# Copies, casts and half of a normalisation moved from VectorE to ScalarE in the opening of a two-part transformer kernel

## The edit

Work moved from VectorE to ScalarE: copying V's values of the opening into place, casting the identity and the masks to bf16, normalising batches 3 to 7 (on ScalarE in two passes: add the negated mean, then multiply by the inverse deviation; VectorE computes the negated mean), and copying the transposed q and k of steps 0 and 1 out of the banks. The sequences of GpSimd, TensorE, ScalarE and VectorE up to the first loop are new. The loops and the end stay.

New functions of ScalarE (VectorE's `a_values` and `masks` go; its one added line stands below them):

```diff
+            def a_values(first, last):
+                act.wait_ge(s_ones, 2)
+                for piece in range(2 if first == 0 else 3):
+                    act.wait_ge(s_ax[piece], 16)
+                for half in range(2):
+                    rows = slice(64 * half, 64 * half + 64)
+                    for s in range(2):
+                        done = nc.scalar.activation(
+                            a_v[rows, first:last, s, :, half, 0:A_DH],
+                            a_x[64 * s:64 * s + 64, first:last, 0, :].rearrange(
+                                "p b (a h d) -> p b a h d", h=2, d=A_DH)[:, :, :, half, :], ACT.Copy)
+                done.then_inc(s_av, 1)
+
+            def a_center(half):
+                act.wait_ge(s_aneg, half + 1)
+                for b in range(*A_GROUPS[half]):
+                    for i, src in enumerate((a_y[:, b, :], a_x[:, b, 1, :])):
+                        last = nc.scalar.activation(a_xn[:, b, i, :], src, ACT.Identity, bias=a_neg[:, b, i:i + 1])
+                last.then_inc(s_acen, 1)
+
+            def a_scale(half):
+                act.wait_ge(s_arstd, half + 1)
+                act.wait_ge(s_acen, 1)
+                for b in range(*A_GROUPS[half]):
+                    for i in range(2):
+                        last = nc.scalar.activation(a_xn[:, b, i, :], a_xn[:, b, i, :], ACT.Identity,
+                                                    scale=a_rstd[:, b, i:i + 1])
+                last.then_inc(s_axn, 1)
+
+            def masks():
+                act.wait_ge(s_const, 16 * CONST_DMAS)
+                act.wait_ge(s_tab, 16 * TAB_DMAS)
+                nc.scalar.activation(ident_bf[:, :], ident[:, :], ACT.Copy).then_inc(s_bf, 1)
+                for rows in (slice(0, 64), slice(64, P)):
+                    for q in range(2):
+                        nc.scalar.activation(mask_bf[rows, :, q, :], mask32[64 * q:64 * q + 64, :, :], ACT.Copy
+                                             ).then_inc(s_bf, 1)
+
+            def first_qT(n):
+                act.wait_ge(s_qT_ps[0], n + 1)
+                nc.scalar.activation(qT[0][:, :, :].rearrange("p a b -> p (a b)"), bank_t0[:, :], ACT.Copy
+                                     ).then_inc(s_qT[0], 1)
+
+            def first_kT(n, t):
+                act.wait_ge(s_kT_ps[t], n + 1)
+                if exists(n - 1):
+                    act.wait_ge(s_s_ps[1], n)
+                nc.scalar.activation(kT[:, :, P * t:P * t + P], bank_t1[:, :].rearrange("p (a b) -> p a b", a=BLOCKS),
+                                     ACT.Copy).then_inc(s_kT[t], 1)
+
...
+                nc.vector.tensor_scalar(a_neg[:, part, :], a_mv[:, part, :, 0], -1.0, None, ALU.mult).then_inc(s_aneg, 1)
```

GpSimd's sequence, and the beginning of TensorE's:

```diff
             a_spread(0)
             a_spread(1)
+            a_spread(2)
             rotary_tables(0)
-            a_spread(2)
             a_spread(3)
+            a_spread(4)
             rest_of_wqkv(0, 0)
+            a_spread(5)
+            a_power(0)
+            a_spread(6)
+            a_spread(7)
+            rotary_tables(1)
             rest_of_wqkv(0, 1)
-            a_spread(4)
-            a_spread(5)
-            rotary_tables(1)
-            a_spread(6)
-            a_power(0)
-            a_spread(7)
             rest_of_wqkv(0, 2)
             add_rotated(0, 0, 0)
             add_rotated(0, 0, 1)
-            add_rotated(0, 1, 0)
             inverse_norms(0, 0)
             normalize(0, 0, 0)
+            add_rotated(0, 1, 0)
+            add_rotated(0, 1, 1)
             normalize(0, 0, 1)
             inverse_norms(0, 1)
             normalize(0, 1, 0)
-            add_rotated(0, 1, 1)
             normalize(0, 1, 1)
             add_rotated(1, 0, 0)
             add_rotated(1, 0, 1)
-            a_power(1)
             inverse_norms(1, 0)
             normalize(1, 0, 0)
             normalize(1, 0, 1)
+            a_power(1)
+            add_rotated(1, 1, 0)
             rest_of_w1(0)
-            rest_of_w1(1)
-            add_rotated(1, 1, 0)
             add_rotated(1, 1, 1)
-            rest_of_wqkv(1, 0)
             inverse_norms(1, 1)
             add_rotated(2, 0, 0)
             normalize(1, 1, 0)
             normalize(1, 1, 1)
+            inverse_norms(2, 0)
             add_rotated(2, 0, 1)
-            inverse_norms(2, 0)
+            rest_of_w1(1)
+            rest_of_wqkv(1, 0)
...
-            keep_clock(4, bank_o)
             a_transpose(1)
             a_scores(0)
-            a_transpose(2)
+            keep_clock(4, bank_o)
             keep_clock(8, bank_o)
             a_scores(1)
-            a_transpose(3)
+            a_transpose(2)
             a_values(0)
             a_scores(2)
-            a_transpose(4)
+            a_transpose(3)
             a_values(1)
             a_scores(3)
-            a_transpose(5)
+            a_transpose(4)
             a_values(2)
             a_scores(4)
+            a_transpose(5)
+            a_scores(5)
             a_transpose(6)
             a_values(3)
-            a_scores(5)
             a_values(4)
             a_transpose(7)
             a_scores(6)
             a_values(5)
             a_scores(7)
-            a_values(6)
             transpose_h(0)
             project(0, 0, 0)
             project(0, 0, 1)
             project(0, 0, 2)
+            a_values(6)
+            project(0, 1, 2)
             project(0, 1, 0)
-            project(0, 1, 2)
             project(0, 1, 1)
             transpose_h(1)
             a_values(7)
             project(1, 0, 0)
+            transpose_q(0, 0)
+            project(1, 0, 2)
+            shift_of_biases()
+            transpose_k(0, 0)
             project(1, 0, 1)
-            project(1, 0, 2)
...
```

ScalarE's and VectorE's sequences:

```diff
             a_transposed(0)
+            a_values(0, A_PIECES[1][1])
             a_transposed(1)
+            a_values(*A_PIECES[2])
             a_exps(0)
             a_transposed(2)
-            a_transposed(3)
             a_copy(0)
             round_wqkv(0, 0)
             a_exps(1)
+            a_transposed(3)
             a_output(0)
-            a_transposed(4)
-            round_wqkv(0, 1)
             a_copy(1)
             a_exps(2)
             a_output(1)
+            a_transposed(4)
             a_copy(2)
+            a_exps(3)
+            a_output(2)
             a_transposed(5)
-            a_output(2)
-            a_exps(3)
-            round_wqkv(0, 2)
+            a_exps(4)
+            a_transposed(6)
             a_copy(3)
-            a_exps(4)
+            a_output(3)
+            round_wqkv(0, 1)
             a_copy(4)
-            a_transposed(6)
-            a_output(3)
             a_exps(5)
             a_output(4)
             a_transposed(7)
+            round_wqkv(0, 2)
             a_copy(5)
+            masks()
             a_exps(6)
+            round_hT(0)
+            round_wqkv(1, 0)
+            squares_of(0, 0, 0)
+            copy_v(0, 0)
+            squares_of(0, 0, 1)
             a_output(5)
             a_copy(6)
-            round_hT(0)
-            squares_of(0, 0, 0)
+            a_output(6)
             a_exps(7)
-            squares_of(0, 0, 1)
-            copy_v(0, 0)
-            a_output(6)
             copy_v(0, 1)
+            round_hT(1)
+            a_copy(7)
             squares_of(0, 1, 0)
-            round_hT(1)
             squares_of(0, 1, 1)
-            a_copy(7)
             a_output(7)
+            round_wqkv(1, 1)
+            scale_w1(0)
             copy_v(1, 0)
+            first_kT(0, 0)
+            first_qT(0)
+            scale_w1(1)
+            round_wqkv(1, 2)
             squares_of(1, 0, 0)
-            scale_w1(0)
-            scale_w1(1)
-            round_w1(0)
-            round_w1(1)
-            round_wqkv(1, 0)
             copy_v(1, 1)
             squares_of(1, 0, 1)
-            round_wqkv(1, 1)
+            first_kT(0, 1)
             exps(0, 0, 0)
+            round_w1(0)
+            exps(0, 0, 1)
+            copy_pT(0, 0, 0)
+            round_hT(2)
+            round_w1(1)
             copy_qT(0)
-            exps(0, 0, 1)
-            round_hT(2)
-            copy_pT(0, 0, 0)
             squares_of(1, 1, 0)
             copy_pT(0, 0, 1)
+            a_center(1)
             squares_of(1, 1, 1)
             exps(0, 1, 0)
             exps(0, 1, 1)
             squares_of(2, 0, 0)
+            first_kT(1, 0)
+            first_qT(1)
+            squares_of(2, 0, 1)
             copy_oT(0, 0)
-            round_wqkv(1, 2)
-            copy_v(2, 0)
-            squares_of(2, 0, 1)
+            a_scale(1)
+            exps(1, 0, 0)
             copy_pT(0, 1, 1)
-            exps(1, 0, 0)
+            squares_of(2, 1, 0)
             exps(1, 0, 1)
             copy_qT(1)
+            first_kT(1, 1)
+            squares_of(2, 1, 1)
+            copy_oT(0, 1)
             copy_pT(1, 0, 0)
-            squares_of(2, 1, 0)
-            copy_oT(0, 1)
-            squares_of(2, 1, 1)
+            copy_pT(1, 0, 1)
```

(97 more changed lines are left out.)

## The program it belongs to

```python
def reference(...):
    x = L0_attn_x                                   # (8, 256, 128) float32
    x = _layernorm(x + _L0_attn_ref(x), axis=-1)    # "opening": dilated attention
    x = _layernorm(x + _L0_ffn_ref(x, ...), axis=-1)
    return x

def _L0_attn_ref(x):       # 16 heads of 8, every second token, segments of 128 tokens, q = k = v = x
    ...
    scores = jnp.einsum('bsqhd,bskhd->bshqk', qh, qh) * scale
    attn = jax.nn.softmax(scores, axis=-1)
    seg_out = jnp.einsum('bshqk,bskhd->bsqhd', attn, qh)
    ...

def _layer(x, wqkv, qs, ksc, wo, lg, lb, w1, b1, w2, b2):   # run twice, DEPTH = 2
    h = shift_token(x)
    q, k, v = jnp.split(h @ wqkv, 3, axis=-1)               # 8 heads of 64
    q = l2norm(q) * qs
    k = l2norm(k) * ksc
    q, k = rotary_xpos(q, k)
    o = local_attention(q, k, v)                            # windows of 64, and the one before
    x = x + o @ wo
    h = layernorm(shift_token(x)) * lg + lb
    a, g = jnp.split(h @ w1 + b1, 2, axis=-1)
    return x + (a * jax.nn.gelu(g, approximate=False)) @ w2 + b2
```

## Where the time went without the edit

| | |
|---|---|
| time, median of 3 runs | 415.65 us (412.93 to 415.77) |
| the profiled execution's own time | 417.82 us |
| its span | 415.9 us |
| busy: TensorE / VectorE / ScalarE / GpSimd | 91% / 83% / 72% / 74% |
| chain that ended last, by engine | PE 54%, issue 13%, DVE 12%, POOL 10%, ACT 4%, DMA 4% |
| mean granted TensorE clock | 0.951 of full |

### Its profile

One profiled execution on the slowest core, in us unless ns is written; L12 is line 12 of the kernel. 1 busy time (PEld: TensorE's weight loads), 2 busy tenths in 40 slices (PEclk: granted clock), 3 DMA queues, 4 the chain that ended last, 5 costly groups with the idle time before them and its releaser, 6 DMA issues.

```text
span 415.9 us, 13243 instructions
## 1 busy us (share of the span) xinstructions
PE 377.8 (91%) x4450; PEld 317.2 (76%) x4450; DVE 345.6 (83%) x772; ACT 298.5 (72%) x909; POOL 307.1 (74%) x273
## 2 busy tenths in 40 slices
PE   7787779698999999999999999999999999999863
PEld 6665557577888888888787878788888888878753
DVE  3678599987898989898989898999999999985543
ACT  1763445868787878787878787878797979878610
POOL 4734279998787878786868696988898988895131
PEclk9786796999999999999999999999999999999886
DMA  5632020042111111111111113111212121112000
GB/s 169 221 74 47 0 77 2 8 97 84 51 46 50 44 50 44 50 44 50 44 50 44 50 44 124 44 55 44 63 44 63 44 63 45 53 35 65 20 16 16
DMA packets 25536, 23.29 MB, mean 56 GB/s; under 512 B 9595, under 2 KB 18469, under 8 KB 25509
## 3 DMA queue, kind: packets, MB, share of 16 engines
q1 hardware_dynamic: 25509, 22.93, 18.4%
HBM read 4.92 MB, written 1.05 MB: 14 GB/s over the span
## 4 chain that ended last, share of the span: by engine, by line
PE 54%; issue 13%; DVE 12%; POOL 10%; ACT 4%; DMA 4%; SPq 1%; DVEq 0%; POOLq 0%; ACTq 0%
PE banks L765 9%; PE banks L924 7%; PE banks L854 5%; PE banks L897 5%; PE banks L871 4%; PE banks L937 3%; DMA x_parts<-x_parts 3%; PE banks L830 2%; PE banks L785 2%; POOL rnorm L504 2%; PE banks L800 2%; PE banks L833 2%; PE banks L886 2%; PE banks L701 2%; DVE ss L1579 2%
## 5 line engine op out<-in xcount | busy, mean ns | idle before, releaser
L504 POOL TENSOR_TENSOR rnorm<-ssf,minus_half 128x16 f32<-128x16 f32 x32 | 93.3, 2916 | 18.4 <-DVE ssf L1584 18.4
L1209 ACT ACTIVATE probs<-banks,smin 128x128 f32<-128x128 f32 x256 | 90.8, 394 | 5.4 <-DVE smin L1591 5.4
L496 POOL TENSOR_TENSOR qrot<-rot_c,rot_s 128x512 f32<-128x512 f32 x32 | 40.8, 1276 | 30.6 <-DVE rot_s L1565 30.5
L1209 ACT ACTIVATION_READ_ACCUMULATOR probs<-banks,smin 128x1 f32 x256 | 60.4, 236 | 0.0
L765 PE MATMUL banks<-wqkv_hi,hT_hi 128*128 128x512 f32 (+1 forms) x96 | 43.3, 451 | 2.6 <-DVE hT_lo L1645 1.8
L1201 ACT ACTIVATE squares<-banks 128x512 f32<-128x512 f32 x64 | 37.1, 608 | 11.7 <-DVE rot_s L1565 11.6
L1562 DVE TENSOR_TENSOR rot_c<-banks,rot_tab 128x512 f32<-128x512 f32 x64 | 43.7, 684 | 1.7 <-PE banks L765 1.5
L854 PE MATMUL banks<-ident,probs 128*128 128x128 f32 x256 | 39.2, 283 | 5.8 <-ACT probs L1209 3.5
L1240 ACT ACTIVATE wqkv_sb<-banks,b_sb 114x256 f32<-114x256 f32 (+1 forms) x48 | 22.7, 474 | 29.3 <-PE banks L924 29.0
L1565 DVE TENSOR_TENSOR rot_s<-banks,rot_tab 128x512 f32<-128x512 f32 x64 | 43.6, 681 | 0.0
L871 PEld LDWEIGHTS banks<-V,probsT 128*64 128x64 f32 x512 | 32.9, 137 | 12.1 <-issue 10.1
(11 more groups left out here) (130 smaller groups left out, 1115.6 us busy)
## 6 DMA issues: line engine op xcount, KB each, us to landing
V<-V_next SPq DMA_DIRECT2D x32, 256.0 KB, 2.3
Vmix<-V_next SPq DMA_DIRECT2D x16, 128.0 KB, 2.4
Vmix<-V SPq DMA_DIRECT2D x16, 128.0 KB, 2.4
wqkv_sb<-in_L_ffn_wqkv_dram SPq DMA_DIRECT2D x2, 768.0 KB, 9.7
xs<-X SPq DMA_DIRECT2D x12, 128.0 KB, 2.0
out_dram<-wqkv_sb SPq DMA_DIRECT2D x8, 128.0 KB, 1.8
x_parts<-x_parts SPq DMA_DIRECT2D x16, 56.0 KB, 2.1
X<-in_L_ffn_w_dram SPq DMA_DIRECT2D x2, 341.0 KB, 7.4
```

What stands on the lines that cost most here:

```text
L496: nc.gpsimd.tensor_tensor((qrot, krot)[which][t][:, :], rot_c[t][:, which, :], rot_s[t][:, which, :], ALU.add).then_inc((s_qrot, s_krot)[w ...
L504: nc.gpsimd.tensor_tensor(rnorm[t][:, :], ssf[t][:, :], minus_half[:, :], ALU.pow).then_inc(s_rnorm[t], 1)
L1209: last = nc.scalar.activation(probs[t][:, h, :], bank_s[:, half, P * (h % 4):P * (h % 4) + P], ACT.Exp, bias=smin[t][:, h:h + 1], scale=-1 ...
```

## A guess before measuring

The prediction took GpSimd's chain of waits before the repeated batches to bound the kernel, so an earlier GpSimd start counts. Savings of 0.5, 1.1 and 1.3 us sum to 2.9 us, giving 412.7 us, range 408.5 to 416.5.

## On the chip

Run time went up by 1.2%.

| | median us | runs | ratio to before, 95% interval |
|---|---|---|---|
| before | 414.52 (412.93 to 415.77) | 4 | |
| after | 419.76 (418.04 to 420.70) | 4 | 1.0118 (1.0072 to 1.0163) |

The change makes the kernel 1.2% slower, 5.2 us. The profiled spans, 415.9 and 418.9 us, lie only 3.0 us apart, since the profiled execution of before took 417.82 us, more than its median; what follows therefore compares places inside the spans as well as medians.

The account below looks back on a forecast made before the run.

Parts of the forecast that it names:

- the sum: Up to the repeated batches: three savings of 0.5, 1.1 and 1.3 us make 2.9 us; nothing else is credited.
- The three terms: Opening and first steps: V's copies 0.5 us, rotary tables 1.1 us, inverse norm 1.3 us, all bringing GpSimd's rotated batches forward.
- Taking V's values off VectorE: Opening: the copies, 1.44 us between two softmax passes of VectorE, leave it; about 0.5 us of that is on the path.
- Putting the rotary tables behind the spread of batch 2: Opening: GpSimd no longer waits for rotary constants before that spread, so TensorE's wait for it goes, saving 1.1 us.
- Taking the inverse norm before the second tile's addition: GpSimd, idle 2.25 us for the second tile's rotation, takes the ready first inverse norm first, saving about 1.3 us.
- What counts is how early GpSimd starts: Before the repeated batches: GpSimd's start of its rotated batches, and whether it is ever held up, sets the end.
- That ScalarE's new load costs nothing: Around the exponentials: six transposed copies, about 0.6 us each, and twenty small passes on ScalarE have no net cost.
- The rival that the prediction gave: 65 to 95 us: ScalarE arrives last at the exponentials, new orders hold TensorE at the entry; about 419 us, slower-by-over-1% chance 0.11.

## Review

### Why the prediction was wrong

The prediction was 412.7 us with a range of 408.5 to 416.5; the kernel takes 419.76.

**The main cause** is TensorE's new order in the opening. The step that failed is the sum: it credited only what lets GpSimd start earlier, and put the new order of TensorE in the opening at nothing, without a reason ("Nothing else is credited, since GpSimd's work up to the repeated stretch is the same"). With that order alone put back and everything else left as changed the kernel took 414.88 us, 0.9984 of before (0.9952 to 1.0016), where the whole change took 1.0118. The last softmax of the opening then began at 38.98 us, against 44.19.

The order has two faults. The surer one: the scores of batch 5 were drawn ahead of the values of batch 3. They waited 2.46 us for VectorE, and transposes whose input had been ready since 24.45 us stood behind them in TensorE's fixed sequence until 28.28. With only these scores put back the kernel took 416.09 us, 1.0040 of before (1.0009 to 1.0070), clear of the whole change (1.0072 to 1.0163). The likely one: twelve idle multiplications (they compute nothing that is used and only keep TensorE busy) stand in one block between the first two scores, where eight had stood, and the four that had filled the wait between the first two transposes are gone. So TensorE came to the block slow: the first scores took 1.16 us, where with the four back in their place they took 0.69 us, and an idle pass took 0.21 us on average (4.99 us for 24), not 0.12 (1.95 us for 16). The second scores began at 13.2 us in place of 10.6. With only the four put back the kernel took 416.93 us, 1.0068 (1.0042 to 1.0094), which overlaps with the whole change, so what the block costs the kernel is not shown as surely as that it runs slow.

The profile's granted clock reads 1.00 in both kernels from 7 to 13 us, but 1.16 us is what the same scores take later where it reads 0.50, and 0.69 us where it reads 1.00: here the durations, not the reading, tell the level. The Trainium skill ("TensorE: Matmul & The Clock Gate", Part 1: The HAM clock gate) says that the lower clock is the default state and that activity releases it; by that the durations agree, and the reading of the granted clock does not.

**The three terms** held in part. Taking V's values off VectorE was to save 0.5 us: with TensorE's opening put back the second softmax began 0.5 us earlier than in before (11.38 against 11.87). Putting the rotary tables behind the spread of batch 2 was to save 1.1 us more: the third scores began 1.2 us earlier in all (14.40 against 15.62), not 1.6, and the first rotated addition of GpSimd 2.0 us earlier (47.46 against 49.48), in part because TensorE now does the values of batch 6 behind the first projections. Taking the inverse norm before the second tile's addition was to save 1.3 us of GpSimd's idle time: the idle time there fell from 2.25 to 1.35 us, so 0.9.

**"What counts is how early GpSimd starts", and that it is not held up afterwards,** failed as a second step. With TensorE's opening put back GpSimd started 2.0 us earlier than in before, but it came to its last rotated addition ahead of the repeated batches, with the same work done by then, at 98.54 us against 98.67. It had waited 4.9 us for VectorE on the way (1.35, 1.81, 1.17 and 0.54), against 2.25 in before, and its share of the chain of waits was 2%, against 10%. Two things made VectorE late. TensorE's new order behind the opening puts the values of batch 6 and V's projection between the first tile's projections and the second tile's q and k, so VectorE rotated that tile at 53.28 us, not at 52.92. And its sum of input and attention took 3.03 us, not 1.40. These two are read from the traces, and no run undid either. The entry into the repeated batches came 0.8 us earlier (105.02 against 105.83), and the time moved by nothing that can be measured.

**That ScalarE's new load costs nothing** is neither refuted nor shown. After the change ScalarE was full from 80 to 90 us, and its 3.02 us of adding the negated means lay in the chain of waits. But with TensorE's opening put back and that load in full, the stretch from the last rotation pass of step 1's first tile to the entry took 38.85 us (66.17 to 105.02), against 39.85 in before (65.98 to 105.83), so no loss shows there. With the normalising back on VectorE, at two places, the kernel took 422.56 and 430.88 us, because a rotation and the DMA queue were held up in its place. Whether a normalising that holds up neither would be faster on VectorE was not tried. The rival that the prediction gave, about 419 us with ScalarE last at the exponentials and the new orders holding TensorE at the entry, came close to the time by luck: with that load in full and TensorE's old opening the time was that of before, and the new order that cost the time lies in the opening, not at the entry.

### What to carry to other kernels

Price every sequence that a diff reorders, not just the work that it moves: in a fixed sequence an operation drawn forward holds back whatever is ready behind it for as long as it waits itself. Idle multiplications that keep TensorE fast did so here in a wait ahead of the first real work; in one block behind it they ran slow and delayed the next scores by 2.5 us (13.18 against 10.67 with four of them moved forward alone). A mark that stands at the same time in two profiles says little unless the same work stands ahead of it in both: the first row minimum came at 71.31 and 71.65 us, while the last pass before it that is alike, a rotation, came at 65.98 and 71.05. And an earlier start of one engine is worth only what the engines that feed it leave of it.

### What the runs showed of the hardware

VectorE's passes from the core's memory to the core's memory can be slowed by GpSimd. The same normalising pass (128 x 128, float32) took 0.34 us while GpSimd computed an inverse norm, and 1.13 to 1.72 us while GpSimd subtracted, multiplied or added (93.8 to 101.7 us, with the normalising at its later place): six passes took 7.9 us. After the change the five passes that form the sum of input and attention took 3.02 us beside two of GpSimd's multiplications, and before it 1.40 us beside an inverse norm. The Trainium skill ("SBUF — State Buffer", Who interferes with whom) describes a pair of ports that VectorE and GpSimd share and that one instruction holds to its end while the other stands blocked. The durations beside additions, subtractions and multiplications agree, since a pass ends about 0.1 us behind one of GpSimd's. Those beside an inverse norm do not: before the change ten normalising passes of 0.34 to 0.35 us each began while one inverse norm ran for 2.9 us (72.06 to 74.96 us), and none of them was held to its end.
